# Attention in pairs of heads: half-height scores, queries rotated by transfers, probabilities scaled late

## Chip, cores and metric

The kernel runs on one core of one Trainium2 chip. The metric is the device time of one execution in microseconds (us), the median of several runs; lower is better. Numbers of the trace come from one profiled execution.

## The reference

The block is a feed-forward part, attention, and the same feed-forward part again. Both normalise first and add to x. The feed-forward part is a mixture of 64 experts with a shared expert; it is not touched. Cut to what matters:

```python
x = x + 0.5 * ffn(layernorm(x))      # 2048 tokens of 128 columns
x = x + attn(layernorm(x))           # B, T, C = 8, 256, 128
x = x + 0.5 * ffn(layernorm(x))

def attn(x):                         # 16 heads, 4 key/value heads, head size 64
    q, k, v = x @ Wq, x @ Wk, x @ Wv           # by heads
    k, v = repeat(k, 4), repeat(v, 4)
    q, k = rope(q), rope(k)          # even and odd columns are rotated as pairs
    p = softmax(causal(q @ k.T / 8))
    return (p @ v) @ Wo
```

All of it is float32.

## The kernel before

The program is written out by hand, engine by engine, with semaphores. In attention a batch of 256 tokens is a unit; batch 0 and batch 7 stand alone, batches 1 to 6 are a loop. On each engine `sequence` walks through the 16 heads of a batch, and each engine has its own lag: while DVE looks for the maxima of head h, PE transposes the probabilities of head h - 3 and projects the pair from some ten heads back.

A query group is four heads. PE projects it into a bank (`q_proj`, L590), ACT copies it to `q_raw` (`copy_q`, L789). A query stands in `qT` as 128 rows: 64 rows of its halves times the cosine, 64 rows of its halves times the sine. DVE computes three of the four 64-row products of a group (`rotate_queries`, L1149), POOL the fourth (`sines`, L343). The sum of both parts is left to the score matmul, which contracts over all 128 rows with keys that stand in `kT` twice, the second time with swapped halves.

```python
mm(bank[h % 2][:, 0:P], qT[:, h, 0:P], kT[:, g, 0:P], start=True, stop=True)
mm(bank[h % 2][:, P:3 * P], qT[:, h, P:T], kT[:, g, :], start=True, stop=True).then_inc(s_qk, 1)
```

These are `qk`, L604 and L605; in the trace every float32 matmul is two matmul records, except a transpose, which is one. DVE adds the causal mask and takes row maxima (`row_max`, L1168 and L1171), ACT takes exponentials and row sums (`exps`, L805 and L807), DVE inverts the sums and multiplies the 128 x 384 probabilities with them (`normalise`, L1157, L1159, L1162). PE transposes the result in three pieces (`p_transposes`, L612), ACT copies it (`copy_p`, L814), PE multiplies it with v for two heads, which fill rows 0 to 63 and 64 to 127 of one bank (`pv`, L627), ACT copies that (`copy_y`, L819), PE projects the pair (`o_proj`, L637), and DVE adds it to x once a batch (`add_o`, L1179).

Order on DVE: in each head first `normalise` of head h - 2, then `row_max` of head h, then what the tables `ROPE_AT` and `ROPE0_AT` put there of rotations. The second half of `normalise` waits for the next head's scores. POOL also rotates keys (`rotate_keys`). PE starts a head's scores when its query group is rotated and the maxima of two heads before are done. Keys and values of the next batch are projected in heads 6 and 8 (`kv_proj`, L570) into `kvn`, keys are transposed in heads 13 and 14 (`k_transposes`, L578). SP has no transfer during attention.

## Time and profile before

| | |
|---|---|
| median of 3 runs | 568.01 us (567.26 to 569.12) |
| the profiled execution, time | 569.2 us |
| its span, first to last instruction | 567.4 us |
| mean granted clock of TensorE, share of full speed | 0.919 |
| busy: PE, DVE, ACT, POOL | 464.3, 442.8, 314.7, 179.6 us |
| one batch of attention in the loop | 38.6 us |

PE is the matmul engine, PEld its weight loads, DVE the vector engine, ACT the scalar engine, POOL and SP the two others; SP only issues transfers. Busy shares are averages over stages: what counts for a change in attention is which wait ends last inside a batch. Matmuls are pipelined, so a busy PE can still have gaps. An operation's mean contains the tail that overlaps the next one on its engine; the chain of waits shows what it added.

### The profile page before, as it was taken

What the parts mean: (1) busy time and instruction counts of PE and PEld (TensorE: products, weight loads), DVE (VectorE), ACT (ScalarE), POOL (GpSimd) and SP (SyncE); (2) the same over time, 40 slices, a digit from 0 to 9 for tenths busy, and PEclk for the clock granted to TensorE, in tenths of its full rate; (3) what the DMA queues carried; (4) which work ended last, traced back from release to release, by engine and by line L of the source; (5) the groups of instructions that cost most, each with busy time, mean ns of one, the idle gap of its engine ahead of it and who ended that gap; (6) DMA issues with size and microseconds to landing.
All of it is one profiled execution on the core that took longest, in us unless ns stands there. A gap on an engine that the chain in (4) does not pass through costs nothing.

```text
span 567.4 us, 10828 instructions
## 1 busy us (share of the span) xinstructions
PE 464.3 (82%) x3138; PEld 339.8 (60%) x3152; DVE 442.8 (78%) x1694; ACT 314.7 (55%) x1043; POOL 179.6 (32%) x218
## 2 busy tenths in 40 slices
PE   0965799947879898998998898989888883579995
PEld 0743677635657566666666676666666653457763
DVE  5796766657798898898998978988989689866661
ACT  1418433324567667777686685777766750643331
POOL 2005771005261362351622612614412000477200
PEclk9965799986799999999999998999989996579998
DMA  9932220000000000000000000000000020322102
GB/s 308 381 83 63 79 75 25 1 0 2 1 1 0 2 1 1 0 0 0 0 0 0 0 0 0 0 0 0 0 2 0 2 75 1 73 78 77 36 1 75
DMA packets 17905, 20.47 MB, mean 36 GB/s; under 512 B 5840, under 2 KB 16208, under 8 KB 17616
## 3 DMA queue, kind: packets, MB, share of 16 engines
q1 hardware_dynamic: 14656, 13.01, 7.0%
q0 software_dynamic: 3072, 6.30, 4.1%
q10 hardware_dynamic: 144, 0.76, 0.3%
q8 instruction: 17, 0.28, 0.2%
q14 instruction: 16, 0.13, 0.1%
HBM read 15.87 MB, written 4.19 MB: 35 GB/s over the span
## 4 chain that ended last, share of the span: by engine, by line
PE 45%; DVE 31%; issue 9%; ACT 7%; POOL 4%; DMA 3%; ACTq 0%; SPq 0%; DVEq 0%; POOLq 0%
PE bank L518 11%; DVE bufA L1149 11%; PE bank L590 5%; PE bank L605 5%; POOL bufB L312 4%; PE bank L612 4%; PE bank L627 3%; PE bank L604 3%; PE bank L637 3%; DVE bufC L1162 2%; DVE bufB L1171 2%; PE bank L505 2%; PE bank L481 2%; DVE bufC L1213 2%; ACT bufC L807 2%
## 5 line engine op out<-in xcount | busy, mean ns | idle before, releaser
L343 POOL TENSOR_TENSOR bufA<-q_raw,const 64x512 f32<-64x512 f32 x32 | 50.9, 1590 | 171.1 <-ACT q_raw L789 162.1
L312 POOL DMA_INDIRECT bufB<-gather_table,token_u x64 | 64.5, 1007 | 105.9 <-DVE token_u L995 87.3
L805 ACT ACTIVATE bufC<-bufB,nmax 128x128 f32<-128x128 f32 x128 | 51.9, 406 | 71.7 <-DVE nmax L1171 71.7
L1149 DVE TENSOR_TENSOR bufA<-q_raw,const 64x512 f32<-64x512 f32 x96 | 84.6, 881 | 7.5 <-ACT q_raw L789 4.8
L605 PE MATMUL bank<-bufC,bufA 128*128 128x256 f32 x256 | 79.1, 392 | 0.0
L604 PE MATMUL bank<-bufC,bufA 128*128 128x128 f32 x256 | 53.9, 293 | 27.6 <-DVE bufA L1149 26.0
L814 ACT COPY bufB<-bank 128x384 f32<-128x384 f32 x128 | 61.3, 479 | 21.5 <-PE bank L612 20.5
L612 PE MATMUL bank<-const,bufC 128*128 128x128 f32 x384 | 67.1, 285 | 5.2 <-DVE bufC L1162 4.7
L518 PE MATMUL bank<-bufA,bufB 128*128 128x256 bf16 (+1 forms) x370 | 63.7, 329 | 5.1 <-issue 4.5
L604 PEld LDWEIGHTS bank<-bufC,bufA 128*128 128x128 f32 x256 | 41.7, 196 | 42.7 <-issue 24.8
L1162 DVE TENSOR_SCALAR bufC<-bufC,rinv 128x256 f32<-128x256 f32 x128 | 48.3, 377 | 22.4 <-PE bank L605 22.2
L807 ACT ACTIVATE bufC<-bufB,nmax 128x256 f32<-128x256 f32 x128 | 63.7, 497 | 0.0
L612 PEld LDWEIGHTS bank<-const,bufC 128*128 128x128 f32 x384 | 44.9, 142 | 25.8 <-DVE bufC L1162 10.8
L627 PE MATMUL bank<-bufB,bufC 128*64 128x256 f32 (+1 forms) x512 | 55.8, 338 | 4.0 <-ACT bufB L819 3.4
L518 PEld LDWEIGHTS bank<-bufA,bufB 128*128 128x128 bf16 x384 | 37.8, 99 | 30.5 <-issue 6.8
L1171 DVE CUSTOM_DVE_ANT_0 bufB<-bank,const 128x256 f32<-128x256 f32 x128 | 53.5, 418 | 0.0
L1159 DVE TENSOR_SCALAR bufC<-bufC,rinv 128x128 f32<-128x128 f32 x128 | 49.0, 383 | 4.5
L627 PEld LDWEIGHTS bank<-bufB,bufC 128*64 128x64 f32 x512 | 31.6, 136 | 34.2 <-issue 16.1
L605 PEld LDWEIGHTS bank<-bufC,bufA 128*128 128x128 f32 x256 | 40.2, 198 | 0.0
L637 PE MATMUL bank<-wo,bufB 128*128 128x128 f32 x256 | 39.3, 276 | 0.0
L1168 DVE CUSTOM_DVE_ANT_0 bufB<-bank,const 128x128 f32<-128x128 f32 x128 | 36.1, 282 | 2.5 <-PE bank L605 2.5
L590 PE MATMUL bank<-xnT,wq 128*128 (+1 forms) x128 | 37.8, 423 | 0.0
(133 smaller groups left out, 854.1 us busy)
## 6 DMA issues: line engine op xcount, KB each, us to landing
w_gu<-gate_up_dram SPq DMA_DIRECT2D x1, 4096.0 KB, 12.5
w_down<-down_dram SPq DMA_DIRECT2D x1, 2048.0 KB, 16.9
gather_table<-xn SPq DMA_DIRECT2D x2, 1024.0 KB, 10.2
x<-x_dram SPq DMA_DIRECT2D x4, 256.0 KB, 6.2
gather_table<-wdense SPq DMA_DIRECT2D x2, 512.0 KB, 3.8
bufB<-gather_table,token_u POOLq DMA_INDIRECT x64, 2.7
const<-shape_constants_dram ACTq DMA_DIRECT2D x1, 741.5 KB, 5.2
result<-x SPq DMA_DIRECT2D x1, 640.0 KB, 3.7
```

The lines of the kernel that those rows point to most:

```text
L312: nc.gpsimd.indirect_dma_start(out=rows[:, j, :], out_offset=None, in_=table, in_offset=bass.IndirectOffsetOnAxis(ap=token_u[:, j:j + 1], ...
L518: last = mm(bank[NEAR_BANK[b]][:, 0:cols.stop - cols.start], yw[:, 4 * c + q, part, :], near_onehot[:, c % 2, q, cols], start=(c == 0 and ...
L590: last = mm(bank[Q_BANK[g]][:, k * T:(k + 1) * T], wq[:, 4 * g + 2 * k:4 * g + 2 * k + 2, :].rearrange("p h d -> p (h d)"), xs, start=True ...
L604: mm(bank[h % 2][:, 0:P], qT[:, h, 0:P], kT[:, g, 0:P], start=True, stop=True)
L605: mm(bank[h % 2][:, P:3 * P], qT[:, h, P:T], kT[:, g, :], start=True, stop=True).then_inc(s_qk, 1)
L612: last = nc.tensor.transpose(bank[4 + k % 2][:, t * P:(t + 1) * P], pr[:, k % 4, t * P:(t + 1) * P], ident)
L627: last = mm(o[:, 0:T] if kt == 0 else o[:, P:T], v[:, kt, g * D:(g + 1) * D], q[:, 0:T] if kt == 0 else q[:, T:3 * P], start=(kt == 0), st ...
L807: nc.scalar.activation(pr[:, r, P:3 * P], sm[:, k, P:3 * P], ACT.Exp, bias=nmax[:, k, 1:2], scale=-1.0, accum_out=rsum[:, r, 1:2]).then_in ...
L814: nc.scalar.copy(pT[:, k % 4, :], bank[4 + k % 2][:, 0:3 * P]).then_inc(s_pt, 1)
L1149: vec.tensor_tensor(out, q_raw[q, :, :], (cos_q if part < 2 else sin_q)[q].unsqueeze(1).to_broadcast([D, 2, T]), ALU.mult).then_inc(s_qrot, 1)
L1162: vec.tensor_scalar(pr[:, r, P:3 * P], pr[:, r, P:3 * P], rinv[:, r, 1:2], None, ALU.mult)\
L1171: vec.tensor_tensor_reduce(out=sm[:, k, P:3 * P], in0=bank[k][:, P:3 * P], in1=causal, scale=-0.125, scalar=3e38, op0=ALU.add, op1=ALU.min ...
```

## The change

Heads come in pairs, a head of one key/value group with a head of the next (the host reorders Wq and Wo by `heads`).

- A rotated query has 64 rows now, and the two heads of a pair share 128 partitions, as do the two key heads. SP moves each query copy with four transfers inside the SBUF that swap half heads (`swap_halves`); POOL multiplies the swapped copy with sines, DVE the plain one with cosines (`cosines`), and DVE adds the two (`add_sines`).
- `qk` issues a pair's score matmuls together: over 64 rows each, head 0 on partitions 0 to 63, head 1 on 64 to 127, into two banks. The first head's bank is 0 always, the second's 1 or 3.
- Probabilities are transposed without being normalised. DVE inverts a pair's row sums (`invert_sums`), SP stores the inverses to DRAM with the row index last (`store_inverse`), and loads them back as rows, each repeated over 64 partitions (`load_inverse_rows`). DVE multiplies the weighted sum with them as it copies it out of its bank (`scale_y`), in place of ACT's copy.
- All projections and key transposes of attention go through bank 2, in the order of `BODY`; `use` numbers them, and each waits for the copy of the one before. DVE copies keys, values and transposed keys; v is used where it was copied to. Keys and values have two slots, so the loop holds two batches.
- The unit of the order is a step of one pair, on SP too.

```diff
@@ -89,7 +92,9 @@
...
-        qT = bufA[:, 0:H * T].rearrange("p (h t) -> p h t", t=T)
+        qT = bufA[:, 0:PAIR * T].rearrange("p (h t) -> p h t", t=T)
+        q_raw = bufA[:, PAIR * T:PAIR * T + 4 * T].rearrange("p (r k t) -> p r k t", r=2, t=T)
+        q_swap = bufA[:, PAIR * T + 4 * T:PAIR * T + 8 * T].rearrange("p (r k t) -> p r k t", r=2, t=T)
...
@@ -257,18 +264,18 @@
...
-        ROPE_AT = {2: (1, (0, 1, 2)), 5: (2, (0,)), 6: (2, (1, 2)), 9: (3, (0, 1)), 10: (3, (2,))}
-        ROPE0_AT = {13: (0,), 14: (1, 2)}
-        KV_AT, Q0_AT, KT_AT = (6, 8), 12, (13, 14)
...
+        PROLOGUE = ("kv0", "kv1", "q0", "kT0", "kT1", "q1")
+        BODY = ("q2", "kv0", "kv1", "q3", "kT0", "q0", "kT1", "q1")
...
+        def use(b, name, last=False):
+            if isinstance(b, int) and b < 0:
+                return PROLOGUE.index(name)
+            return b * len(BODY) + (len(PROLOGUE) + (("q2", "q3") if last else BODY).index(name))
+        Q_STEP = {1: (0, 2), 3: (0, 3), 5: (1, 0), 7: (1, 1)}
+        S_BANK = ((0, 1), (0, 3))
...
@@ -288,12 +295,59 @@
...
+            def swap_halves(b, g, copied):
+                wait(sp, s_pcopy, copied)
+                for h in range(4):
+                    dst = slice(32 * h, 32 * h + 32)
+                    src = slice(32 * (h ^ 1), 32 * (h ^ 1) + 32)
+                    sp.dma_start(q_swap[dst, g % 2, :, :], q_raw[src, g % 2, :, :]).then_inc(s_swap[g % 2], 16)
+            def store_inverse(b, p):
+                wait(sp, s_rinv, b * PAIR + (p + 1))
+                sp.dma_start(inv_dram[p % 4].rearrange("k (j p) -> p k j", p=P), rinv[:, p % 4, :, :],
+                             allow_slow_non_contiguous=True)\
+                    .then_inc(s_rdram, 16)
+            def load_inverse_rows(b, p):
+                wait(sp, s_rdram, (b * PAIR + (p + 1)) * 16)
+                for k in range(2):
+                    sp.dma_start(inv_rows[k * D:(k + 1) * D, p % 2, :],
+                                 inv_dram[p % 4, k:k + 1, :].to_broadcast([D, T])).then_inc(s_rb[p % 2], 16)
+            def attention_step(b, p, first=False, last=False):
+                if p > 0 or not first:
+                    store_inverse(b, p - 1)
+                if p in Q_STEP and not (last and p > 3):
+                    nb, g = Q_STEP[p]
+                    swap_halves(b + nb, g, use(b, f"q{g}", last) + 1)
+                if p > 0 or not first:
+                    load_inverse_rows(b, p - 1)
...
@@ -327,22 +381,26 @@
...
+                wait(pool, s_swap[g % 2], (b * 2 + (g // 2 + 1)) * 64)
+                nc.gpsimd.tensor_tensor(q_swap[:, g % 2, :, :], q_swap[:, g % 2, :, :],
+                                        sin_q.unsqueeze(1).to_broadcast([P, 2, T]), ALU.mult).then_inc(s_qsin, 1)
+            def attention_batch(b, slot, last=False, first=False):
+                sines(b, 1)
+                if not last:
+                    rotate_keys(b + 1, 0, 1 - slot, use(b, "kv0") + 1, use(-1 if first else b - 1, "kT0") + 1)
+                sines(b, 2)
+                if not last:
+                    rotate_keys(b + 1, 1, 1 - slot, use(b, "kv1") + 1, use(-1 if first else b - 1, "kT1") + 1)
+                sines(b, 3)
+                if not last:
+                    sines(b + 1, 0)
...
@@ -560,127 +614,128 @@
...
+            def qk(b, p, slot, first):
+                if p % 2 == 0:
+                    wait(pe, s_qrot, b * QG + (p // 2 + 1))
+                if p == 0:
+                    wait(pe, s_pcopy, use(-1 if first else b - 1, "kT1") + 1)
+                wait(pe, s_max, b * H + (2 * p - 1))
+                halves = (slice(0, D), slice(D, P))
+                banks = [bank[S_BANK[p % 2][k]] for k in range(2)]
+                for k in range(2):
+                    mm(banks[k][:, 0:P], qT[halves[k], p, 0:P], kT[halves[k], slot, p // 4, 0:P],
+                       start=True, stop=True)
+                for k in range(2):
+                    last = mm(banks[k][:, P:3 * P], qT[halves[k], p, P:T], kT[halves[k], slot, p // 4, :],
+                              start=True, stop=True)
+                last.then_inc(s_qk, 1)
+            def p_transposes(b, h):
+                wait(pe, s_exp, b * H + (h + 1))
+                wait(pe, s_pt, b * H + (h - 1))
...
+                def attention_step(b, p, slot, first=False, last=False, tail=False):
+                    if not tail:
+                        qk(b, p, slot, first)
+                    if (p >= 1 or not first) and (p < 1 or not tail):
+                        p_transposes(b, 2 * p - 2)
+                    if not tail and p in Q_STEP and not (last and p > 3):
+                        nb, g = Q_STEP[p]
+                        q_proj(b + nb, g, use(b, f"q{g}", last))
+                    if (p >= 2 or not first) and (p < 2 or not tail):
+                        pv(b, p - 2, slot if p >= 2 else 1 - slot)
+                    if not tail and not last:
+                        if p in (1, 2):
+                            kv_proj(b + 1, p - 1, use(b, f"kv{p - 1}"))
+                        if p in (4, 6):
+                            k_transposes(b + 1, p // 2 - 2, use(b, f"kT{p // 2 - 2}"))
+                    if (p >= 1 or not first) and (p < 1 or not tail):
+                        p_transposes(b, 2 * p - 1)
+                    if p >= 3 or not first:
+                        o_proj(b, p - 3)
...
@@ -768,101 +823,76 @@
...
+                def copy_q(b, g, use_at):
+                    wait(act, s_proj, use_at + 1)
+                    wait(act, s_qrot, b * QG + (g - 1))
+                    wait(act, s_swap[g % 2], (b * 2 + g // 2) * 64)
+                    nc.scalar.copy(q_raw[:, g % 2, :, :].rearrange("p k t -> p (k t)"), bank[2][:, :])\
+                        .then_inc(s_pcopy, 1)
...
+                def attention_step(b, p, first=False, last=False, tail=False):
+                    before_first = first and p == 0
+                    if not before_first:
+                        copy_p(b, 2 * p - 2)
+                    if not tail:
+                        exps(b, 2 * p)
+                        if p in Q_STEP and not (last and p > 3):
+                            nb, g = Q_STEP[p]
+                            copy_q(b + nb, g, use(b, f"q{g}", last))
+                    if not before_first:
+                        copy_p(b, 2 * p - 1)
+                    if not tail:
+                        exps(b, 2 * p + 1)
...
@@ -1133,48 +1169,62 @@
...
+                def cosines(b, g, copied):
+                    wait(dve, s_pcopy, copied)
+                    vec.tensor_tensor(qT[:, 2 * g:2 * g + 2, :], q_raw[:, g % 2, :, :],
+                                      cos_q.unsqueeze(1).to_broadcast([P, 2, T]), ALU.mult).then_inc(s_qcos, 1)
+                def add_sines(b, g):
+                    wait(dve, s_qcos, b * QG + (g + 1))
+                    wait(dve, s_qsin, b * QG + (g + 1))
+                    vec.tensor_tensor(qT[:, 2 * g:2 * g + 2, :], qT[:, 2 * g:2 * g + 2, :], q_swap[:, g % 2, :, :],
+                                      ALU.add).then_inc(s_qrot, 1)
...
+                def invert_sums(b, p):
+                    wait(dve, s_exp, b * H + (2 * p + 2))
+                    vec.reciprocal(rinv[:, p % 4, :, :], rsum[:, p % 4, :, :]).then_inc(s_rinv, 1)
+                def scale_y(b, p, next_scores=None):
+                    wait(dve, s_pv, b * PAIR + (p + 1))
+                    wait(dve, s_rb[p % 2], (b * (PAIR // 2) + (p // 2 + 1)) * 32)
+                    if next_scores is not None:
+                        wait(dve, s_qk, next_scores + 1)
+                        wait(dve, s_exp, next_scores * 2 - 1)
+                    vec.tensor_tensor(yT[:, p % PAIR, :], bank[6][:, 0:T], inv_rows[:, p % 2, :], ALU.mult)\
+                        .then_inc(s_y, 1)
...
@@ -1197,36 +1247,63 @@
...
+                def attention_step(b, p, slot, first=False, last=False):
+                    P_next = b * PAIR + (p + 1)
+                    if first and p < 3:
+                        dve.wait_ge(s_qk, p + 1)
+                        wait(dve, s_exp, 2 * p - 1)
+                    row_max(b, 2 * p)
+                    if p >= 1 or not first:
+                        invert_sums(b, p - 1)
+                    if p == 3 and not first:
+                        add_o(b - 1)
+                    if p % 2 == 1 and not (last and p > 5):
+                        nb, g = divmod(p // 2 + 1, QG)
+                        add_sines(b + nb, g)
+                    row_max(b, 2 * p + 1)
+                    if p == 0:
+                        cosines(b, 1, use(-1 if first else b - 1, "q1") + 1)
+                    elif p % 2 == 0 and not (last and p > 4):
+                        nb, g = divmod(p // 2 + 1, QG)
+                        cosines(b + nb, g, use(b, f"q{g}", last) + 1)
+                    if not last:
+                        if p in (1, 2):
+                            copy_kv(b + 1, p - 1, 1 - slot, use(b, f"kv{p - 1}"))
+                        if p in (4, 6):
+                            copy_kT(b + 1, p // 2 - 2, 1 - slot, use(b, f"kT{p // 2 - 2}"))
+                    else:
+                        early_statistics(p)
+                        if p == PAIR - 1:
+                            early_statistics(p + 1)
+                    if p >= 2 or not first:
+                        scale_y(b, p - 2, None if last and p == PAIR - 1 else P_next)
+                copy_kv(0, 0, 0, use(-1, "kv0"))
+                copy_kv(0, 1, 0, use(-1, "kv1"))
+                statistics(1, 1)
+                for part in (2, 3):
+                    statistics(1, part)
+                    normalise_tokens(1, part - 1)
+                normalise_tokens(1, 3)
+                cosines(0, 0, use(-1, "q0") + 1)
+                copy_kT(0, 0, 0, use(-1, "kT0"))
+                copy_kT(0, 1, 0, use(-1, "kT1"))
...
@@ -1270,12 +1347,13 @@
...
+    heads = [8 * (p // 4) + 4 * k + p % 4 for p in range(8) for k in range(2)]
...
-        "wq": np.concatenate([even, odd], axis=2),
+        "wq": np.concatenate([even, odd], axis=2)[:, heads],
-        "wo": a["attn_Wo"],
+        "wo": a["attn_Wo"].reshape(16, 64, 128)[heads].reshape(1024, 128),
```

Where the order moves, L-numbers are those of the kernel that the row belongs to. On PE, the last two heads of the first batch before, with the second set of key transposes (L604 and L605 scores, L612 transposes of probabilities, L637 output projection, L578 key transposes, L627 weighted sum):

```order
L604 MATMUL bank<-bufC,bufA 128x128
L605 MATMUL bank<-bufC,bufA 128x256
L612 MATMUL bank<-const,bufC 128x128 x3
L637 MATMUL bank<-wo,bufB 128x128 x2
L578 MATMUL bank<-const,bufB 128x128 x4
L604 MATMUL bank<-bufC,bufA 128x128
L605 MATMUL bank<-bufC,bufA 128x256
L627 MATMUL bank<-bufB,bufC 64x256 x2
L627 MATMUL bank<-bufB,bufC 64x128 x2
L612 MATMUL bank<-const,bufC 128x128 x3
```

And in the changed kernel a step of one pair with the second set of key transposes (L651 and L654 scores, L663, L677, L628, L689 as above):

```order
L651 MATMUL bank<-bufC,bufA 128x128 x2
L654 MATMUL bank<-bufC,bufA 128x256 x2
L663 MATMUL bank<-const,bufC 128x128 x3
L677 MATMUL bank<-bufB,hT 64x256 x2
L677 MATMUL bank<-bufB,hT 64x128 x2
L628 MATMUL bank<-const,bufB 128x128 x2
L663 MATMUL bank<-const,bufC 128x128 x3
L689 MATMUL bank<-wo,bufB 128x128 x2
```

The scores of two heads stand together, of the same columns as before, and two key transposes are left of four.

On DVE, one head before with a rotation (L1157 to L1162 normalisation, L1168 and L1171 maxima, L1149 rotation):

```order
L1157 RECIPROCAL rinv<-rsum 128x2 [waits exp]
L1159 TENSOR_SCALAR bufC<-bufC,rinv 128x128 [waits row_sum_inverse]
L1162 TENSOR_SCALAR bufC<-bufC,rinv 128x256 [waits scores_psum]
L1168 ISA bufB,nmax<-bank,const 128x128
L1168 ISA nmax 128x1
L1171 ISA bufB,nmax<-bank,const 128x256
L1171 ISA nmax 128x1
L1149 TENSOR_TENSOR bufA<-q_raw,const 64x2x256 [waits q_copied]
```

And in the changed kernel the second half of an odd step (L1202 inversion, L1183 sum of the rotation, L1218 and L1221 maxima, L1211 scaling):

```order
L1202 RECIPROCAL rinv<-rsum 128x4 [waits exp]
L1183 TENSOR_TENSOR bufA<-bufA 128x512 [waits q_sin,q_cos]
L1218 ISA bufB,nmax<-bank,const 128x128
L1218 ISA nmax 128x1
L1221 ISA bufB,nmax<-bank,const 128x256
L1221 ISA nmax 128x1
L1211 TENSOR_TENSOR bufB<-bank,bufB 128x256 [waits scores_psum,exp,inverse_rows1,y_psum]
```

The normalisation of a head's 384 columns has gone; the scaling of a pair's 256 columns waits for the inverse rows, for the weighted sum and for the next pair's scores, and the next maxima stand behind it.

On SP, what stood behind the loads of weights before (L294 and L296 table, L299 first half of the result):

```order
L294 DMA gather_table<-xn 128x16x128
L296 DMA gather_table<-wdense 128x16x64
L294 DMA gather_table<-xn 128x16x128
L296 DMA gather_table<-wdense 128x16x64
L299 DMA result<-x 128x10x128
```

And two steps of the changed kernel, which repeat through all batches (L317 store of inverses, L312 swaps, L325 loads of inverse rows):

```order
L317 DMA inverse_row_sums<-rinv 128x4x1
L312 DMA bufA<-bufA 32x512 x4
L325 DMA bufB<-inverse_row_sums 64x256 x2
L317 DMA inverse_row_sums<-rinv 128x4x1
L325 DMA bufB<-inverse_row_sums 64x256 x2
```

The swaps of every second step stand between a store and its loads, and each pair of loads waits for the store ahead of it.

## Rows read from the trace of the kernel before

**Rows 1.** The page's busy times: us, share of the span, instructions.

```profile
PE 464.3 (82%) x3138; PEld 339.8 (60%) x3152; DVE 442.8 (78%) x1694; ACT 314.7 (55%) x1043; POOL 179.6 (32%) x218
```

**Rows 2.** One batch: stretch, length, busy (count) PE, PEld, DVE, ACT, POOL, clock, DMA, GB/s.

```profile
224.37:262.96 38.59, 34.64 (x240) 25.58 (x236) 33.87 (x126) 27.75 (x100) 14.28 (x19) 1.00 0.00 0
```

**Rows 3.** The chain of waits in that batch: start, us added, what.

```profile
224.37 1.65 DVE bufA L1149
...
226.05 0.69 DVE bufA L1149
...
244.96 0.20 DVE bufB L1168
...
245.16 0.34 DVE bufB L1171
...
248.36 0.86 PE bank L590 x4
249.23 0.22 PE bank L604 x2
249.45 0.43 PE bank L605 x2
249.88 0.80 PE bank L627 x8
250.68 0.48 PE bank L612 x3
...
252.25 0.33 PE bank L612 x3
252.58 0.45 PE bank L637 x4
```

**Rows 4.** The waits in that batch: for what, us in total, times, longest.

```profile
PE bank L604 <- DVE bufA L1149: 3.1, 3, 1.6
```

**Rows 5.** Groups of instructions in that batch: count, busy us, mean ns, idle before.

```profile
L1149 DVE TENSOR_TENSOR bufA<-q_raw,const 64x512 f32<-64x512 f32 x12 | 10.2, 852 | 1.1 <-ACT q_raw L789 0.8
...
L807 ACT ACTIVATE bufC<-bufB,nmax 128x256 f32<-128x256 f32 x16 | 8.0, 497 | 0.0
...
L805 ACT ACTIVATE bufC<-bufB,nmax 128x128 f32<-128x128 f32 x17 | 6.9, 407 | 8.5 <-DVE nmax L1171 8.5
...
L1159 DVE TENSOR_SCALAR bufC<-bufC,rinv 128x128 f32<-128x128 f32 x16 | 6.4, 397 | 0.6
L1162 DVE TENSOR_SCALAR bufC<-bufC,rinv 128x256 f32<-128x256 f32 x16 | 6.0, 375 | 2.4 <-PE bank L605 2.4
...
L1157 DVE RECIPROCAL rinv<-rsum 128x2 f32<-128x2 f32 x16 | 2.6, 160 | 0.6 <-ACT bufC L807 0.5
L789 ACT COPY q_raw<-bank 128x512 f32<-128x512 f32 x4 | 2.3, 569 | 0.0
...
L1179 DVE TENSOR_TENSOR x<-x,bank 128x256 f32 x1 | 0.4, 421 | 0.0
```

**Rows 6.** An issue on SP (start, us), and transfers: count, KB each, us to landing.

```profile
481.76 0.36 SPq L296 DMA_DIRECT2D gather_table<-wdense  x1
...
gather_table<-wdense SPq DMA_DIRECT2D x2, 512.0 KB, 3.8
...
result<-x SPq DMA_DIRECT2D x1, 640.0 KB, 3.7
...
result<-x SPq DMA_DIRECT2D x1, 384.0 KB, 2.8
```

**Rows 7.** Timeline where attention begins and where its exponentials end: start, us, instruction.

```profile
124.00 0.86 DVE L890 BATCH_NORM_STATS2 stats<-x 128x6 f32<-128x128 f32 x4
...
128.48 0.58 ACT L783 COPY hT<-bank 128x512 f32<-128x512 f32 x1 [1.37 <-PE bank L570]
...
139.23 0.77 PE L604 MATMUL bank<-bufC,bufA 128*128 128x128 f32 x2 [0.66 <-ACT bufC L796]
...
449.67 0.19 ACT L807 ACTIVATION_READ_ACCUMULATOR bufC<-bufB,nmax 128x1 f32 x1
```

More of the change, by code:

```diff
@@ L239, in macaron_block @@
         s_exp = sem("exp")
-        s_nrm = sem("normalised")
+        s_rinv = sem("row_sum_inverse")
+        s_rdram = sem("inverse_in_dram")
+        s_rb = [sem(f"inverse_rows{r}") for r in range(2)]
         s_tr = sem("pT_psum")
@@ new lines, in exps, with copy_p @@
+                                         scale=-1.0, accum_out=sums[:, 1:2]).then_inc(s_exp, 1)
+                def copy_p(b, h):
+                    wait(act, s_tr, b * H + (h + 1))
+                    wait(act, s_pv, b * PAIR + ((h - 4) // 2 + 1))
+                    nc.scalar.copy(pT[:, h % 4, :], bank[4 + h % 2][:, 0:3 * P]).then_inc(s_pt, 1)
+                def attention_step(b, p, first=False, last=False, tail=False):
[11 more added lines that the diff above has]
+                        exps(b, 2 * p + 1)
+                        if p == 0 and not last:
+                            copy_x(b + 1, use(-1 if first else b - 1, "kv1") + 1)
@@ new lines, in attention @@
+                with dve.Fori(0, B // 2 - 1) as it:
+                    for u in range(2):
+                        for p in range(PAIR):
+                            attention_step(it * 2 + (1 + u), p, (1 + u) % 2)
+                for p in range(PAIR):
+                    attention_step(B - 1, p, (B - 1) % 2, last=True)
+                invert_sums(B, -1)
+                scale_y(B, -2)
+                token_scales(2, 0)
+                normalise_group(2, range(4))
+                scale_y(B, -1)
@@ L1231, in _ @@
+                normalise_group(2, range(4, 12))
+                add_o(B - 1)
             ffn(0)
```

389 lines of the change are left out of this document (134 added, 255 removed).

## Prediction

> **What bounds the kernel now.** I read the page first, then a table of stretches, then the chain of waits inside one batch, then the costs of single operations. The page says that PE is busy 82% of the span and DVE 78% [rows 1]: neither engine alone sets the time. The table of stretches shows why attention decides: a batch of 16 heads takes 38.6 us, eight of them more than half the span, and in each PE works 34.6 us, DVE 33.9, ACT 27.8, POOL 14.3, at the full granted clock, with the transfers idle [rows 2].
>
> The chain of waits inside that batch [rows 3] alternates. In its first half DVE carries it: rotations of queries, 0.69 us alone and up to 1.65 when POOL computes sines at the same time. In its second half PE carries it, one operation behind the other: scores of a head 0.22 + 0.43, three transposes 0.33 (0.48 right behind the weighted sum), weighted sum of a pair 0.80, output projection of a pair 0.45, query projection 0.86, and by the same rates key and value projection 0.86 (as many columns) and four key transposes 0.44. Added over a batch, PE's own work is 16 x (0.65 + 0.33) + 8 x (0.80 + 0.15 + 0.45) + 4 x 0.86 + 2 x 0.86 + 2 x 0.44 = 32.9 us. The other 5.7 us of 38.6 are waits. The list of waits shows the largest of PE: 3.1 us in which the scores wait for rotated queries [rows 4]. So the batch is PE's work plus DVE's lateness.
>
> **What the change does to each engine, per batch.**
>
> PE. Scores: the program issues the two heads of a pair one behind the other, on rows 0 to 63 and 64 to 127 and into two banks. No row of the trace has two such row halves in turn. The nearest is the weighted sum, whose two heads use two column halves: eight matmuls, 2 x 2 x (256 + 128) columns, that at the score matmuls' rate (0.43 for two of 256, 0.22 for two of 128) would take 1.30 us one by one, took 0.80, and made the transposes behind them 0.15 longer [rows 3]. Scores of a pair have the same columns, so I take 0.95 including that switch; the bounds are 0.64 (halves side by side, nothing for the switch) and 1.45 (no overlap, and the switch). Key transposes halve, 2 x 0.22. The rest is unchanged, so a step of one pair is 0.95 + 0.33 + 0.95 + 0.33 + 0.45 = 3.01, and a batch 8 x 3.01 + 3.44 + 1.72 + 0.44 = 29.7 us, 3.2 less than now.
>
> The row shows the price of a switch between a full and a half array, 0.15 us [rows 3]. The Trainium skill (TensorEngine Tiling (Array Packing), Key Properties) says that changing the tiling mode drains the engine; that speaks against this change, which doubles the number of switches, and the trace agrees. The same page says that tiles on different rows run at the same time; no run here shows it yet, and by it alone a pair of scores would be the 0.64 of the lower bound.
>
> DVE. Removed: twelve half-height rotations, 10.2 us; both normalisations, 6.4 + 6.0; eight of sixteen reciprocals, 1.3 [rows 5]; and the copy of v, not counted. Added: four cosine products and four sums over all 128 rows, 512 columns each, 0.69 as the shorter rotations [rows 3], 5.5 us; eight scalings of 256 columns out of a bank, 0.42 as the output addition [rows 5], 3.4; two copies of 512 and two of 256 columns at the same two durations, 2.2. DVE falls from 33.9 to about 21.1 us. Where sines of POOL run beside them, a product costs up to 1.65, some 4 us more in all; DVE still has some eight to spare, so I cost this at nothing. Its cover is that the next scores wait only for the maximum of the pair's first head: if that is gone, each late product costs about 0.9.
>
> ACT loses the copies of y and of keys and values, so it needs less than the 27.8 us of now. POOL has as many sine products, over 128 rows but of the same columns, and shorter key rotations: less than its 14.3. Neither bounds a batch.
>
> SP. New per batch: eight stores of inverse sums (512 pieces of 4 bytes), sixteen loads, sixteen swaps. An issue takes 0.36 us on SP [rows 6], about 0.41 with its gap. No transfer of 4-byte pieces is in the trace. The two stores of the result land in 2.8 and 3.7 us for 768 and 1280 pieces of 512 bytes; over 16 engines that is 0.028 us a piece and 1.45 fixed [rows 6]. By it a store of inverses lands in 1.45 + 32 x 0.028 = 2.35 us, a load of 64 rows of 1 KB in about 1.65. I bound the store by 1.45 below and by 3.8 above, the dense-weight table with 2048 pieces of 256 bytes [rows 6], and take 2.35, as its pieces cost time by number.
>
> Does it fit? The reciprocal of pair p ends about 1.3 us behind the scores of step p+1 (scaling 0.42, maximum 0.20 + 0.34, reciprocal 0.16, handovers [rows 3, 5]), and the scaling that needs the rows runs behind the scores of step p+3: two steps minus 1.3, or 6.1 us at 29.7 a batch. In a step without a swap the way is 0.1 + 2.35 + 0.1 + 0.41 + 1.65 + 0.1 = 4.7 us. In a step with one, SP waits between for the query copy (maximum at 1.1, exponentials 0.41 + 0.50, copy 0.57 [rows 5]: 2.55 behind the scores) and issues four swaps, 1.65, ahead of the loads: 5.0. Both fit, by about 1 us. SP itself is busy or waiting 3.4 + 3.6 of 7.4 us in two steps, which also fits, barely. A swapped query has two steps to land and to pass POOL, with one key rotation ahead of it there.
>
> Waits that remain. All projections now share one bank: in step 1 the key projection must wait for the query copy, some 0.5 us. For the narrow fits above I allow 1.4 us a batch. That makes **31.6 us a batch**.
>
> Ends. DVE copies keys and values before the remaining statistics. Now these start at 124.0, while the first projection is there for its copy only at 128.5 [rows 7], and the second waits for DVE's copy of the first. I estimate two such turns, nearly 8 us, of which DVE makes up a part in waits that it had; the first scores move from 139.2 to about 145.2. At the end the way of the last inverse (5 us) lies beside the square root's table load and the normalisation of twelve tiles, which end as late today; I count 1 us.
>
> **Sum.** From the first scores (139.2) to the last exponentials (449.9) the trace has 310.7 us = 8 x 38.6 + 1.9 [rows 2, 7]. New: 8 x 31.6 + 1.9 = 254.7, so 56.0 less; 6.0 and 1.0 come back: 49.0. The profiled execution took 569.2 us; less 49.0 that is 520.2. The median of the runs, 568.0, lies 1.2 lower, so I forecast **519 us**.
>
> **Rivals.**
> - *The halves do not overlap.* Scores cost 1.45 a pair, 0.5 more: 33.7 + 1.2 (PE hides more) = 34.9 a batch, 26 us above the forecast: 545. For it: no row has row halves. Against: the column halves overlap.
> - *The transfers bind, but less than today's waits do.* SP waits for each store before it issues loads, so a step is at least landing + 0.95. At a landing of 3.0 that is 31.6 a batch, at 3.5 it is 35.6: 551; the interval is 535 to 566, with SP waiting for DMA and DVE's scaling waiting for inverse_rows.
> - *Slower: one mechanism, the store's landing.* The same loop, store, wait, two loads, on SP: from a landing of 3.9 us on, eight steps of 4.85 are longer than 38.6. At 4.5 a batch is 43.6 and the kernel 519 + 8 x 12.0 = 615. For it: pieces of 4 bytes are 64 times smaller than any whose landing the trace shows, so their price may be of another kind. Against: 2048 pieces of 256 bytes landed in 3.8, four times as many as here. The Trainium skill (DMA: Bandwidth & Descriptors, Rules for kernel authors and Specifications) has such a transfer made of one descriptor per element, each below the 512 bytes under which a read-modify-write takes place; no run here shows its price.
> - *Faster still.* Scores at 0.79 and no wait but the 0.5: 28.9 a batch, 497.
>
> **How the numbers follow.** Forecast 0.60, with its own range 507 to 535 (30.1 to 33.6 a batch); faster still 0.06; no overlap 0.12; transfers bind 0.10; slower 0.12. From 503 to 553 about 8 in 10 are held: left out are the slower case, the upper end of the binding transfers and the lowest times. About 0.3% is what a measurement of this kernel can tell from no change; of the binding transfers 0.02 lies there, the rest is faster. So faster 0.86, same 0.02, slower 0.12.
>
> **What would show it.** Right: a batch of about 31.6 us, PE busy over 90% of it; score matmuls of a pair in about 0.8 to 0.95; DVE near 21 us; stores landing in about 2.4 and no scaling that waits long for inverse_rows; first scores near 145. Wrong: SP waiting for its stores nearly all the time, PE idle ahead of the scores with DVE's scaling as its releaser, or score matmuls that start only when the other half has ended.

## The result, and the profile after

The changed kernel took **1000.5 us** (median of 4 runs, 999.6 to 1004.6), the kernel before on the same chip 568.5: a ratio of **1.762** (95% interval 1.756 to 1.768). The forecast was 519 us with a range of 503 to 553. The kernel became slower where it was forecast to become faster, and the rival "slower", with a price of 615 us, was far too cheap.

The page of the changed kernel, first its busy times (us, share of the span, instructions), then the chain that ended last, by engine and by line:

```profile
PE 536.6 (54%) x3106; PEld 366.8 (37%) x3120; DVE 334.1 (33%) x1430; ACT 289.5 (29%) x931; POOL 147.8 (15%) x186
...
DMA 67%; PE 11%; SPq 7%; DVE 7%; issue 3%; POOL 3%; ACT 1%; DVEq 0%; POOLq 0%
DMA inverse_row_sums<-rinv 65%; SPq L325 7%; PE bank L572 6%; POOL bufB L366 3%; PE bank L559 1%; PE bank L535 1%; DMA bufB<-gather_table,token_u 1%; DVE xn L941 1%; DMA x<-x_dram 1%; DVE left L979 1%; PE bank L430 1%; PE bank L548 1%; PE bank L522 1%; DVE stats L920 1%; DVE sel L981 1%
```

Beside [rows 1], DVE works 109 us less, as the change meant, and no engine is busy for much more than half the time. Two thirds of the span are one transfer: the store of the inverses from `rinv` to DRAM. The chain of waits in the loop (start, us added, what) shows how it comes to that:

```profile
446.50 10.01 DMA inverse_row_sums<-rinv
456.51 0.02 issue
456.52 0.48 SPq L325
457.00 0.04 issue
457.04 0.60 SPq L325
...
457.76 10.61 DMA inverse_row_sums<-rinv
...
468.39 0.45 SPq L325
468.83 0.05 issue
468.88 0.59 SPq L325
...
469.58 9.98 DMA inverse_row_sums<-rinv
```

A store lands after 10 us, SP issues the two loads (L325), then the next store begins its 10 us: 11 to 12 us a pair here, and nothing else is on the chain. All 64 stores of the run are on it, with 7.9 to 12.9 us each, 10.0 in the middle and 10.1 on the mean; from one store's start to the next it is 11.4 us on the mean. The lists of waits, first SP's, then the engines' (for what: us in total, times, longest):

```profile
SPq L325 <- DMA inverse_row_sums<-rinv: 530.0, 64, 11.3
```

```profile
DVE bufB L1211 <- DMA bufB<-inverse_row_sums: 517.4, 54, 17.0
ACT bufC L846 <- DVE nmax L1221: 383.8, 58, 14.2
PE bank L677 <- DVE bufB L1211: 366.6, 52, 14.3
```

So the stall travels: SP waits for the store, DVE's scaling of y (L1211) for the rows, PE's weighted sum (L677) for the scaling, since it must not write its bank before, and ACT for maxima that DVE, which stands in the scaling, computes late. One batch as a stretch (length, busy with counts of PE, PEld, DVE, ACT, POOL, clock, transfers, GB/s), beside [rows 2]:

```profile
423.80:516.20 92.40, 41.24 (x213) 27.71 (x214) 19.49 (x92) 22.83 (x79) 7.45 (x9) 0.69 0.16 23
```

The mean granted clock is 0.69 here, so part of the stretch ran at 1.2 GHz and part at 2.4, where before all of it ran at 2.4. PE idles for some 6 us of every step; its 41 us of busy time, against 34.6 before, are less work at a lower clock, not more work.

Below, "a batch" is (last exponential's end - first scores' start - 1.9) / 8, as in the prediction's sum: 38.6 us before, 89.2 after.

### The profile page after: what moved, and what is told of

It reads as the page before. It is cut to its first block, busy times and chain, and to the rows that moved or that the text cites. A ratio compares the mean times of both kernels' runs of the same rounds, so it can differ in the third digit from the quotient of the medians.

```text
span 997.7 us, 10845 instructions
## 1 busy us (share of the span) xinstructions
PE 536.6 (54%) x3106; PEld 366.8 (37%) x3120; DVE 334.1 (33%) x1430; ACT 289.5 (29%) x931; POOL 147.8 (15%) x186
## 4 chain that ended last, share of the span: by engine, by line
DMA 67%; PE 11%; SPq 7%; DVE 7%; issue 3%; POOL 3%; ACT 1%; DVEq 0%; POOLq 0%
DMA inverse_row_sums<-rinv 65%; SPq L325 7%; PE bank L572 6%; POOL bufB L366 3%; PE bank L559 1%; PE bank L535 1%; DMA bufB<-gather_table,token_u 1%; DVE xn L941 1%; DMA x<-x_dram 1%; DVE left L979 1%; PE bank L430 1%; PE bank L548 1%; PE bank L522 1%; DVE stats L920 1%; DVE sel L981 1%
## 5 line engine op out<-in xcount | busy, mean ns | idle before, releaser
L1211 DVE TENSOR_TENSOR bufB<-bank,bufB 128x256 f32<-128x256 f32 x64 | 27.2, 425 | 544.5 <-DMA bufB<-inverse_row_sums 517.4
L677 PE MATMUL bank<-bufB,bufC 128*64 128x256 f32 (+1 forms) x256 | 44.4, 492 | 197.4 <-DVE bufB L1211 197.4
L677 PE MATMUL bank<-bufB,hT 128*64 128x256 f32 (+1 forms) x256 | 42.4, 473 | 169.2 <-DVE bufB L1211 169.2
L391 POOL TENSOR_TENSOR bufA<-bufA,const 128x512 f32<-128x512 f32 x32 | 41.0, 1281 | 556.8 <-DMA bufA<-bufA 556.8
L677 PEld LDWEIGHTS bank<-bufB,bufC 128*64 128x64 f32 x256 | 23.2, 197 | 217.4 <-DVE bufB L1211 140.5
L677 PEld LDWEIGHTS bank<-bufB,hT 128*64 128x64 f32 x256 | 22.2, 190 | 188.4 <-DVE bufB L1211 126.6
L663 PE MATMUL bank<-const,bufC 128*128 128x128 f32 x384 | 90.4, 358 | 0.1
L663 PEld LDWEIGHTS bank<-const,bufC 128*128 128x128 f32 x384 | 56.3, 181 | 52.2 <-issue 47.3
L689 PE MATMUL bank<-wo,bufB 128*128 128x128 f32 x256 | 59.9, 380 | 0.0
L689 PEld LDWEIGHTS bank<-wo,bufB 128*128 128x128 f32 x256 | 54.4, 294 | 0.3 <-issue 0.3
L1221 DVE CUSTOM_DVE_ANT_0 bufB<-bank,const 128x256 f32<-128x256 f32 x128 | 53.7, 419 | 0.0
L654 PE MATMUL bank<-bufC,bufA 64*128 64x256 f32 x256 | 52.7, 499 | 0.0
L651 PE MATMUL bank<-bufC,bufA 64*128 64x128 f32 x256 | 43.4, 428 | 0.7 <-DVE nmax L1221 0.7
L1218 DVE CUSTOM_DVE_ANT_0 bufB<-bank,const 128x128 f32<-128x128 f32 x128 | 35.3, 276 | 3.9 <-PE bank L654 3.7
L430 PE MATMUL bank<-const,xn 128*128 128x128 f32 x48 | 12.5, 417 | 41.6 <-DVE xn L941 41.6
```

The lines of the kernel that those rows point to most:

```text
L651: mm(banks[k][:, 0:P], qT[halves[k], p, 0:P], kT[halves[k], slot, p // 4, 0:P], start=True, stop=True)
L654: last = mm(banks[k][:, P:3 * P], qT[halves[k], p, P:T], kT[halves[k], slot, p // 4, :], start=True, stop=True)
L663: last = nc.tensor.transpose(bank[4 + h % 2][:, t * P:(t + 1) * P], pr[:, h % 4, t * P:(t + 1) * P], ident)
L677: last = mm(o[:, 0:T] if kt == 0 else o[:, P:T], kvn[slot][:, kt, G * D + g * D:G * D + (g + 1) * D], pt[:, 0:T] if kt == 0 else pt[:, T:3 ...
L689: last = mm(bank[7][:, j * C:(j + 1) * C], yT[:, q, j * P:(j + 1) * P], wo[:, q, :], start=(q == 0 and j == 0), stop=(q == PAIR - 1 and j ...
L1221: vec.tensor_tensor_reduce(out=sm[:, k, P:3 * P], in0=s[:, P:3 * P], in1=causal, scale=-0.125, scalar=3e38, op0=ALU.add, op1=ALU.min, accu ...
```

## The experiments

Each is one edit of the changed kernel. Where no interval is given, a kernel was run once; the medians of the kernel before beside them were 567 to 569 us.

### e1, e2: what makes the store slow?

The first edit (e1) keeps the bytes and cuts the pieces to 128; the second (e2) keeps the 512 pieces of 4 bytes and moves them apart.

```diff
-sp.dma_start(inv_dram[p % 4].rearrange("k (j p) -> p k j", p=P), rinv[:, p % 4, :, :], ...)
+sp.dma_start(inv_dram[p % 4].rearrange("k t -> (k t)").rearrange("(p n) -> p n", p=P),      # e1
+             rinv[:, p % 4, :, :].rearrange("p k j -> p (k j)"))
+sp.dma_start(inv_wide[p % 4, :, :, 0].rearrange("k (j p) -> p k j", p=P), rinv[:, p % 4])   # e2: [4, 2, T, 128]
```

> The store of each pair sends the same 2 KB as 128 pieces of 16 bytes in place of 512 of 4 bytes; the inverses then lie in another order, so the rows that are loaded hold the wrong tokens' inverses. Theory A, a price for each piece: the store of the changed kernel landed in about 10.1 us, 1.45 us of which I take as fixed, so 128 pieces land in 1.45 + 8.65 x 128/512 = 3.6 us, a step of SyncE takes 4.8 us, a batch 38.6 us, and the run about 575 us. Theory B, a fixed latency of a store to DRAM whose landing is waited for: still about 10 us landing and 1000 us. Between them, 700 to 800 us, if a piece costs by its bytes as well.

> The 512 pieces of 4 bytes stay, but each goes to its own 512 bytes of DRAM; the loads wait for the store as before and read two rows of a constant input, so the output is scaled by those and not by the inverses. Theory A, a price for each piece wherever it goes: landing about 10 us, 1000 us. Theory C, pieces that share a 512-byte stretch of DRAM hold each other up: landing falls to the 2.35 to 4.5 us that the prediction allowed, and the run to 519 to 615 us.

e1 took 557.1 us and e2 551.9. The issues of e2 (count, KB each, median us to landing) and then those of e1:

```profile
inverse_spread<-rinv SPq DMA_DIRECT2D x64, 2.0 KB, 2.3
```

```profile
inverse_row_sums<-rinv SPq DMA_DIRECT2D x64, 2.0 KB, 2.2
```

e2 decides. It has as many pieces of the same size, and lands in 2.3 us, what the prediction had for the store (2.35). Theory A, a price for each piece, falls (for e1 it asked 3.6 us, and 2.2 came); so does B, a fixed latency. Theory C stands: what costs is that 128 pieces share each 512 bytes of DRAM.

e2 also loads a constant in place of the rows just stored. That is not what made the store fast: the first store of the changed kernel is issued ahead of any load of inverses, and it already took 9.02 us. In the chain of the changed kernel, this store and one from a step without a swap:

```profile
150.87 9.02 DMA inverse_row_sums<-rinv
...
436.75 8.53 DMA inverse_row_sums<-rinv
```

And the busy share (tenths) and the throughput of the 16 transfer engines during the second of them, its 8.53 us in 40 slices:

```profile
DMA  3847784000000000000000000000000000000000
GB/s 14 91 106 178 89 105 17 0 0 0 0 0 0 0 0 0 0 0 0 0 0 0 0 0 0 0 0 0 0 0 0 0 0 0 0 0 0 0 0 0
```

All packets are through after 7 slices, 1.5 us. For the other 7.0 us the engines show nothing, and then the landing is reported. So the pieces are not slow to send; the delay comes behind the last packet, and the trace does not show what happens there.

### e6, e5, e12, e13, e14: how does it depend on the crowding?

All keep the pieces at 4 bytes. e6 stores one head's inverses only; e5, e13 and e14 have one piece every 64, 8 and 16 bytes; e12 stores 16 of the 128 partitions.

```diff
+sp.dma_start(inv_dram[p % 4, 0].rearrange("(j p) -> p j", p=P), rinv[:, p % 4, 0, :], ...)             # e6
+inv_wide = nc.dram_tensor("inverse_spread", [4, 2, T, 16], f32, kind="Internal").ap()                   # e5
+inv_wide = nc.dram_tensor("inverse_spread", [4, 2, T, 2], f32, kind="Internal").ap()                    # e13
+inv_wide = nc.dram_tensor("inverse_spread", [4, 2, T, 4], f32, kind="Internal").ap()                    # e14
+sp.dma_start(inv_dram[p % 4].rearrange("k (j p) -> p k j", p=P)[0:16], rinv[0:16, p % 4, :, :], ...)    # e12
```

> Only the first head's inverses of a pair are stored, 256 pieces of 4 bytes side by side, and both loads read them, so the second head of each pair is scaled by the first's inverses. If each 512 bytes take their 128 pieces one after the other and the stretches go side by side, the landing stays at about 10 us and the run at about 1000. If all pieces of a store stand in one line, the landing is 2.3 + 7.7 / 2 = 6.1 us, a step 3.9 us shorter, and the run about 1000 - 64 x 3.9 = 750 us.

> As in e2, where each 4-byte piece had its own 512 bytes and the store landed in about 2.3 us, but 64 bytes apart, so eight pieces share each 512 bytes instead of the 128 of the changed kernel; the loads read a constant input again. Theory C (pieces that share 512 bytes are written one after the other): the 7.7 us between 2.3 and 10.0 over 128 pieces is 0.06 us for each that shares, so eight land in about 2.3 + 0.5 = 2.8 us and the run takes about 552 to 565 us. Its rival, that pieces hold each other up over a wider stretch of DRAM, gives a landing well above 4 us and over 600 us.

> Only the first 16 partitions' inverses are stored: 64 pieces of 4 bytes, in four groups of 16 neighbours (64 bytes), each group in another 512 bytes; the loads read a constant input. If the count in 512 bytes decides (128 in the changed kernel, landing 10; 32 in e1, 2.1; 8 in e5, 2.3), 16 land in about 2.3 us and the run takes about 550 us. If neighbours inside 64 bytes decide (16 in the changed kernel, 4 in e1, one in e5), it lands in about 10 us as the full store did, and takes about 1000 us.

> All 512 pieces of 4 bytes, 8 bytes apart, so 64 of them share each 512 bytes; the loads read a constant input. If the cost is one turn for each piece that shares a stretch, the landing follows the count: 10.1 us for 128, so 0.078 a piece, about 5 us for 64; SyncE's step is then about 6.2 us, a batch about 50, and the run some 516 + 8 x (50 - 31.3) = 665 us (620 to 710). If only pieces that touch each other are slow, it lands in about 2.3 us and the run takes about 550 us.

> As e13, 16 bytes apart, 32 pieces in each 512 bytes, the count of e1 with all 512 pieces: 32 x 0.078 = 2.5 us, hardly more than the 2.3 of pieces far apart, and about 550 to 560 us. If the sum of pieces matters beside the count in a stretch, or pieces 16 bytes apart still hold each other up, it lands in 5 us or more and takes over 620 us.

| kernel | pieces | of them in 512 bytes | landing, median us | run, us |
|---|---|---|---|---|
| changed | 512 | 128 | 10.0 | 1000.5 |
| e6 | 256 | 128 | 10.5 | 1010.4 |
| e13 | 512 | 64 | 4.4 | 644.6 |
| e14 | 512 | 32 | 3.0 | 566.8 |
| e1 | 128, of 16 bytes | 32, touching | 2.2 | 557.1 |
| e12 | 64 | 16, touching | 2.1 | 555.0 |
| e5 | 512 | 8 | 2.3 | 549.4 |
| e2 | 512 | 1 | 2.3 | 551.9 |

The rows behind the first and the third line of that table, from the issues of e6 and of e13:

```profile
inverse_row_sums<-rinv SPq DMA_DIRECT2D x64, 1.0 KB, 10.5
```

```profile
inverse_spread<-rinv SPq DMA_DIRECT2D x64, 2.0 KB, 4.4
```

Half the pieces at the same crowding cost the same (e6), as if different stretches went side by side and the pieces of one stretch waited for each other. With the number of pieces kept, the landing rises with the crowding, and more than in proportion at the end: 2.3, 3.0, 4.4, 10. For 64 I expected 5 us and a run of 620 to 710; 4.4 and 645 fit. For 32 I expected 2.5 us and 550 to 560, from a fixed price for each piece that shares; 3.0 and 567 lie above that. Nor is the count in a stretch all: e1 has the same 32, in fewer and larger pieces, and lands in 2.2. Touching by itself is harmless at 16 pieces to a stretch (e12); whether it adds to the last rise, from 4.4 to 10, is not shown, as only the changed kernel and e6 have both. That the stretch is 512 bytes and not 256 or 1024 is not settled: e6 excludes 2048, and e12, which has few pieces in all, speaks against 64.

### e3, e7: does the rest of the forecast hold?

Without a store SP loads two rows of a constant input once the reciprocal is there (e3); then the same with the loads ahead of the swaps (e7).

```diff
-                    store_inverse(b, p - 1)
+                    load_inverse_rows(b, p - 1)          # e7: here; e3: still behind the swaps
                 if p in Q_STEP and not (last and p > 3):
                     swap_halves(b + nb, g, use(b, f"q{g}", last) + 1)
-                    load_inverse_rows(b, p - 1)
```

> No store and no wait for its landing: SyncE loads the two rows from a constant input once the reciprocal is there, so the output is scaled by constants. If the store's landing was the only term that I mis-sized, the rest of the forecast must hold: about 519 us (503 to 553), a batch of about 31.6 us, TensorE near 29.7 us of it, at the full granted clock. If the two loads or the swaps bind as well, 551 us or more, with SyncE or GpSimd waits for transfers on the chain.

> As e3 (no store, rows from a constant input: 546 us, 27 above the forecast), but SyncE issues the two loads of a step ahead of its four swaps. In e3 the chain runs through the copy of the query, four swap issues of 0.63 us, a load issue of 0.55 and its landing of 2.6. If this order is the rest of what I missed, a batch falls from about 35 to 31.6 us and the run to about 519 to 525 us. If loads or swaps as such bind, it stays within some 5 us of 546.

e3 took 546.4 us, a batch 34.7: 27 us above the forecast, so a second step had failed. The chain of waits of e3 in a step with a swap (start, us, what):

```profile
240.56 0.57 ACT bufA L834
241.15 0.54 SPq L312
241.73 0.59 SPq L312
242.37 0.60 SPq L312
243.01 0.59 SPq L312
243.71 0.53 SPq L322
244.28 2.69 DMA bufB<-shape_constants_dram
247.09 0.32 DVE bufB L1208
```

The copy of the query ends at 241.13, the four swaps (L312) take SP 2.5 us to issue, a load (L322) 0.53 and its landing 2.69, and then DVE scales y. e7 took 516.3 us, a batch 31.3. Two batches of it as stretches, columns as above:

```profile
270.00:301.30 31.30, 29.86 (x228) 20.52 (x230) 20.32 (x93) 23.97 (x84) 9.71 (x15) 1.00 0.24 65
301.30:332.60 31.30, 29.88 (x230) 20.34 (x229) 19.92 (x92) 23.98 (x84) 10.05 (x14) 1.00 0.24 66
```

PE 29.9 us of 31.3, DVE 20.1: close to the prediction's sums for PE (29.7) and DVE (21.1), and to its time, once no store is waited for and no swap stands ahead of the loads. The scores of a pair in its chain of waits, where each row is both heads' matmuls of 128 and of 256 columns:

```profile
276.45 0.42 PE bank L646 x4
276.87 0.43 PE bank L649 x4
```

That is 0.85 us for a pair. One behind the other, by [rows 3], it would be 2 x (0.22 + 0.43) = 1.30: the row halves run side by side.

### e10: is late scaling needed?

Probabilities normalised on DVE ahead of the transposes, as before; pairs, full-height rotations and swaps kept.

```diff
-vec.reciprocal(rinv[:, p % 4, :, :], rsum[:, p % 4, :, :])          # and store, loads
+vec.reciprocal(inv, rsum[:, h // 2 % 4, k, :])                      # for each head
+vec.tensor_scalar(pr[:, r, 0:P], pr[:, r, 0:P], inv[:, 0:1], None, ALU.mult)
+vec.tensor_scalar(pr[:, r, P:3 * P], pr[:, r, P:3 * P], inv[:, 1:2], None, ALU.mult)
-vec.tensor_tensor(yT[:, p % PAIR, :], bank[6][:, 0:T], inv_rows[:, p % 2, :], ALU.mult)
+vec.tensor_copy(yT[:, p % PAIR, :], bank[6][:, 0:T])
```

> Late scaling undone, the rest of the change kept: VectorE normalises the probabilities of each head ahead of the transposes as the kernel before did, and the scaling of y becomes a plain copy; no inverse is moved to rows. By the rows of before VectorE gains 12.4 us of products and 1.3 of reciprocals a batch, 19.5 + 13.7 = 33.2 us, and TensorE loses nothing (29.7). VectorE then sets about 33.5 to 35 us a batch: 535 to 560 us, about 548. If pairs of scores and shorter rotations are worth nothing by themselves, it stays at 567.

It took 569.5 us, a ratio of 1.0013 (0.998 to 1.005) to before: no gain, and my 548 was wrong. The waits of e10:

```profile
PEld bank L641 <- DVE bufC L1185: 73.6, 85, 5.5
PE bank L641 <- DVE bufC L1185: 42.7, 47, 5.3
```

The products of the normalisation (L1184, L1185) are back between ACT's exponentials and PE's transposes (L641), and there PE and its weight loads wait. A batch is 37.4 us with neither engine full (in four stretches of 36 us from 230 on, DVE is busy 29.6 of each on the mean and PE 29.3). So pairs, full-height rotations and swaps gain nothing in this order, and the 50 us that e7 lies below the kernel before beside it came only with the normalisation off that path. That they can gain nothing by themselves is not shown: e10 normalises a head right ahead of its transposes, where the kernel before left a head's distance between the two, and no version of e10 with that distance was run.

### e4, e8, e9: the inverses to rows by TensorE

No inverse goes through a transfer. PE puts a 128 x 128 block of inverses into the free columns of the transposes' bank, ACT's copy takes 512 columns for 384, and DVE scales with it. e4 makes the block with two matmuls, e8 with a transpose of a reciprocal that is written out over 128 columns, e9 with the same transpose of a copy.

```diff
+for k in range(2):                                                                       # e4, on PE
+    mm(bank[4 + h % 2][k * D:(k + 1) * D, 3 * P:4 * P],
+       rinv[:, q % 4, k, j:j + 1].to_broadcast([P, D]), ident, start=True, stop=True)
+nc.tensor.transpose(bank[4 + h % 2][:, 3 * P:4 * P], rinv[:, q % 2, j, :], ident)        # e8, e9, on PE
+vec.reciprocal(rinv[:, p % 2], rsum[:, p % 4] ... .to_broadcast([P, TPB, 2, D]))         # e8, on DVE
+vec.reciprocal(rsmall[:, p % 4], rsum[:, p % 4])                                         # e9, on DVE
+vec.tensor_copy(rinv[:, p % 2], rsmall[:, p % 4] ... .to_broadcast([P, TPB, 2, D]))
+nc.scalar.copy(pT[:, h % 4, :], bank[4 + h % 2][:, 0:4 * P])                             # all, on ACT
```

> The inverse rows come from TensorE: behind the transposes of each head two matmuls with the inverse, broadcast over 64 columns, against the identity put a 128x128 block of them into the free columns of the transposes' bank, and ScalarE's copy of the probabilities takes them along (512 columns for 384). No transfer of the inverses is left. Taking the 128x128 transposes' price (0.36 us in the changed kernel at a granted clock of 0.72, so about 0.25 at full clock) and two such matmuls side by side, this adds about 16 x 0.25 = 4 us of TensorE and 2 us of ScalarE to a batch: 33.7 us a batch, about 536 us (515 to 570). If the theory that the transfers through DRAM were the whole loss is wrong, it stays far above 600 us.

> As e4 (571 us, TensorE busy all through a batch of 35.8 us, two such matmuls 0.37 us for each head), but VectorE writes the reciprocals out over 128 columns and TensorE transposes that block, one transpose of 0.16 us for each head. TensorE loses 16 x 0.21 = 3.4 us of a batch: about 32.4 us, and 571 - 8 x 3.4 = 544 us (535 to 556). VectorE's reciprocals grow from 4 to 256 columns, some 0.25 us a pair, with 16 us of a batch to spare. If something other than TensorE's work held e4, it stays near 571.

> As e8 (567 us; there the reciprocal of 256 columns took 1.75 us of VectorE, which stood 4.5 us at a time in the way of the scores and of TensorE), but the reciprocal stays at 4 columns and a copy of about 0.3 us spreads it over 128 columns before TensorE transposes it. TensorE then has its 32.5 us of a batch as in e8 and little to wait for: 33 us a batch, about 545 us (535 to 556). If it was not the reciprocal that held e8, it stays near 567.

e4 took 570.6 us (ratio 1.0056, 1.0028 to 1.0084): a batch of 37.6 us in which PE is full. A stretch of 36 us of e4:

```profile
266.00:302.00 36.00, 35.75 (x279) 22.81 (x277) 19.26 (x87) 23.73 (x80) 10.66 (x14) 1.00 0.12 29
```

A row of its chain of waits, a head's two matmuls:

```profile
242.58 0.37 PE bank L651 x4
```

I had 0.25 for these. e8 took 566.7 us (1.0007, 0.998 to 1.003): PE's load fell as expected (in two stretches of 36 us from 250 on it is busy 32.5 of each), but waits for the long reciprocal on DVE (31.1 of each) ate it. Its group of reciprocals (busy us, mean ns, idle before), then the same work in e9, with PE's transposes of the block:

```profile
L1194 DVE RECIPROCAL rinv<-rsum 128x256 f32<-128x256 f32 x64 | 111.9, 1748 | 0.6 <-ACT bufC L836 0.5
```

```profile
L652 PE MATMUL bank<-const,rinv 128*128 128x128 f32 x128 | 35.3, 276 | 5.0 <-DVE rinv L1198 5.0
L1198 DVE COPY rinv<-rsmall 128x256 f32<-128x256 f32 x64 | 22.9, 358 | 2.2
...
L1196 DVE RECIPROCAL rsmall<-rsum 128x4 f32<-128x4 f32 x64 | 11.1, 173 | 0.8 <-ACT bufC L838 0.7
```

A reciprocal of 256 columns takes 1.75 us, one of 4 columns and a copy 0.53. With that e9 took **537.2 us, 0.942 of the kernel before (0.938 to 0.947)**: the fastest version here that does all of the reference's work, 463 us below the changed kernel and 32 below the one before.

### e11: the way through DRAM, mended

```diff
+sp.dma_start(inv_dram[p % 4].rearrange("(p n) -> p n", p=P), rinv[:, p % 4].rearrange("p k j -> p (k j)"))
+sp.dma_start(inv_rows[k * D:(k + 1) * D, p % 2, 0:510], inv_dram[p % 4:p % 4 + 1, 2 * k:2 * k + 510].to_broadcast(...))
+in1 = inv_rows[:, p % 2, :].rearrange("p (t n) -> p n t", n=4)[:, 0:TPB, :]                 # scaling
+SP, step p: load_inverse_rows(b, p - 2); store_inverse(b, p - 1); swap_halves(...)
```

> The way through DRAM kept, but as 128 pieces of 16 bytes (a partition's four inverses side by side, as in e1); each load takes 2040 bytes from an offset that brings its own head's inverses into the same columns, and the scaling reads every fourth column. A step of SyncE loads the rows of the pair before, whose store has long landed, then stores, then swaps, so SyncE waits for no landing. Landing theory: loads of twice the bytes land in some 3 us, SyncE needs (0.55 + 1.1) x 2 + 2.5 = 5.8 us of two steps, 7.9 us: a batch of 32.5 to 34.5 us, about 535 us (520 to 555). If small stores as such are the trouble, more than 600 us.

It took 578.5 us, 1.015 of before (1.010 to 1.020). The loss by crowding is gone, but my 535 was wrong, and it is no gain. Its chain of waits:

```profile
254.17 0.54 SPq L312
...
257.02 0.52 SPq L324
257.58 3.03 DMA bufB<-inverse_row_sums
260.73 0.32 DVE bufB L1211
```

It is e3's chain again: the load now belongs to the pair before, but it stands behind the last step's swaps, and on this chain it lands in 2.9 to 4.5 us (3.2 in the middle of all such loads). Moving the load one step is no help if the swaps still go ahead of it.

## Why the prediction was wrong

- **The step that failed: the store's landing.** The prediction took it as 512 pieces by number and put it at 2.35 us, between 1.45 and 3.8; it measured 10.0. The price was taken by number from the result's stores, pieces of 512 bytes [rows 6], each of which fills a stretch. For pieces that stand apart it is right: e2 landed in 2.3. The 128 neighbours in each 512 bytes cost the other 7.7. The upper bound, from the dense-weight table, had the same flaw: its 256-byte pieces go to rows of 768 bytes (192 columns), so no two of them share 512 bytes.
- **The mechanism was on record, as the rival "slower".** Store, wait, two loads, one after the other on SP: a step of landing + 0.95, longer than today's from 3.9 us on. The measured step is 11.4, a landing of 10.1 and some 1.2 for the two issues. With 10.1 for 4.5 the rival's own formula gives 519 + 8 x (8 x 11.05 - 31.6) = 973, near the 1000. Its price and its chance (0.12) were too small because I asked how many pieces there were and not where they fell.
- The sentence from the Trainium skill that stood beside that rival (DMA: Bandwidth & Descriptors, Specifications: under 512 bytes a read-modify-write) names a size, and by size alone e2 would have been as slow as the change. The runs differ: single 4-byte pieces in 512 bytes of their own land in 2.3 us, and the price comes with the sharing. That read-modify-writes of one stretch wait for each other would fit the table above, and so would the idle engines before the landing; no run here shows that this is what happens.
- **A second step failed, hidden by the first: SP in a step with a swap.** I had 1.65 us for four swap issues, 0.41 for a load's, 1.65 for its landing, and called it a fit with 1 us to spare. Measured in e3: 2.5, 0.53 and 2.69. That is 2.0 us more, so about 1 us late in four steps of a batch; e3's 34.7 against e7's 31.3 says 3.4. So a store that landed in the forecast 2.35 would not have given 519 either: e2, with 2.3, took 552, at the very end of the range, mostly by this second step. The Trainium skill (DMA: Bandwidth & Descriptors, Issuing engines are not separate DMA queues) calls the time to initiate a transfer usually small beside the transfer. In e3 one issue took 0.53 to 0.60 us beside a landing of 2.69, but four stood ahead of that load and took 2.5 together.
- **Right, by e7: the engines' work.** PE 29.9 us of a batch (29.7), DVE 20.1 (21.1), with the scores of a pair at 0.85 to 0.88 in e7's loop (0.95). In the changed kernel, first scores at 146.4 (145.2).
- **The sum of the miss, 481.5 us:** crowding of the store 449 (changed kernel to e2), the store's own landing 5.5 (e2 to e3), loads behind swaps 30 (e3 to e7), and e7 2.7 below the forecast. e2, e3 and e7 load a constant in place of the inverses, so these are prices of waits, each from one run.
- My expectations of e4, e8, e10 and e11 missed too: each took the loss off one wait and met another (PE full, a slow reciprocal, the normalisation ahead of the transposes, the swaps on SP).

## What to carry to other kernels

Before you send small pieces to DRAM, look at where neighbours in the pattern fall: a transposing store that fills rows with 4-byte pieces crowds them into the same bytes, and that, not their number, was the price here. A loop that waits for a transfer's landing on the queue that issues others must be costed with every issue that stands ahead of it. When late scaling needs a per-row value along columns, a transpose of a broadcast block on TensorE (0.28 us a head here) was cheaper than either way through DRAM that gave the right rows.

## What I had not expected of the hardware

- A store whose packets were through after 1.5 us was reported landed after 8.5.
- 256 pieces of 4 bytes in two stretches of 512 bytes took as long (10.5 us) as 512 in four (10.0), while 512 pieces 64 bytes apart took 2.3.
- VectorE's reciprocal costs by columns: 173 ns for 4, 1748 for 256, where a copy of 256 took 358.
- An issue on SP mostly took 0.37 to 0.60 us for the transfers of this change, in the middle 0.52 for a store of inverses and 0.58 for a swap, against 0.36 for the table's store [rows 6].
- Two matmuls into different column halves with 64 weight columns together took 0.37 us in e4's chain, not much less than two of full width one after the other (0.44 by the 0.22 of [rows 3]), while the row halves of the scores took two thirds of their sum (0.85 of 1.30), as the column halves of the weighted sum did before (0.80 of 1.30).
